# Folding each warp patch in half before its row sum

### What is the reference?

```python
hmid = relu(conv1x1(u, w_f1, b_f1))
flow = conv1x1(hmid, w_f2, b_f2)            # 32 heads x 2
value = conv1x1(u, w_v, b_v)                # 32 heads x 4 channels
px = mod(((gx + 1.0) * Wi - 1.0) * 0.5, Wi) # grid = base grid + flow
py = mod(((gy + 1.0) * Hi - 1.0) * 0.5, Hi)
out = gather(y0i, x0i) * w00 + gather(y0i, x1i) * w01 \
    + gather(y1i, x0i) * w10 + gather(y1i, x1i) * w11
x = x + out
```

### What was edited?

After a round's product is in `prod`, a new addition adds the second 18 rows of each head onto the first 18, in place. VectorE waits for it on a new semaphore, and the sum then reads 18 rows of 4 channels per head, where it read 36.

```diff
+        folded = sem("folded")
...
                     dve.wait_ge(prod_ready, n + 1)
+                    rows = prod[:, q % 2, :].rearrange("p (h e) -> p h e", e=YW * CI)
+                    half = YW * CI // 2
+                    dve.tensor_tensor(rows[:, :, 0:half], rows[:, :, 0:half], rows[:, :, half:], ALU.add
+                                      ).then_inc(folded, 1)
+                    dve.wait_ge(folded, n + 1)
                     dve.tensor_reduce(warped[:, k, u, heads, :],
-                                      prod[:, q % 2, :].rearrange("p (h y c) -> p h c y", y=YW, c=CI), X, ALU.add
+                                      rows[:, :, 0:half].rearrange("p h (y c) -> p h c y", c=CI), X, ALU.add
                                       ).then_inc(reduced, 1)
```

### Where does the old version spend its time?

One profiled execution on the slowest core, in us unless ns is written; L12 is line 12 of the kernel. 1 busy time (PEld: TensorE's weight loads), 2 busy tenths in 40 slices (PEclk: granted clock), 3 DMA queues, 4 the chain that ended last, 5 costly groups with the idle time before them and its releaser, 6 DMA issues.

```text
span 24255.6 us, 356846 instructions
## 1 busy us (share of the span) xinstructions
PE 16870.3 (70%) x75816; PEld 11606.1 (48%) x75816; DVE 18118.5 (75%) x37463; ACT 9226.7 (38%) x24331; POOL 12076.1 (50%) x12390
## 2 busy tenths in 40 slices
PE   5777533777777777777667774337777767777777
PEld 4555422544444454444445553334444444544444
DVE  5444523999999999999854445239999979999998
ACT  2333211444444444444333332124444434444444
POOL 0000000777777777777600000017777777777777
PEclk8888766888888988888878887668888888888888
DMA  2000255222222222222210003542222222222222
GB/s 79 25 26 26 99 162 142 36 36 36 36 36 35 36 36 36 36 36 36 50 57 26 26 25 114 161 130 36 36 36 35 35 31 35 35 36 35 36 36 32
DMA packets 3363110, 1233.49 MB, mean 51 GB/s; under 512 B 2154915, under 2 KB 3336998, under 8 KB 3353894
## 3 DMA queue, kind: packets, MB, share of 16 engines
q1 hardware_dynamic: 2966310, 1122.68, 19.3%
q0 software_dynamic: 395776, 102.11, 4.9%
HBM read 758.52 MB, written 464.91 MB: 50 GB/s over the span
## 4 chain that ended last, share of the span: by engine, by line
DVE 44%; issue 18%; PE 16%; DMA 8%; SPq 6%; POOL 4%; ACT 3%; DVEq 1%; ACTq 0%; POOLq 0%
DVE space_a L995 12%; DVE warped L1007 11%; PE banks L1095 6%; SPq L485 4%; POOL near L629 4%; DMA space_b<-in_x 3%; DVE space_a L906 3%; DMA space_a<-x_scratch 3%; DMA near<-neighbour_table,idx 2%; PE bank L1144 2%; DVE space_a L1028 2%; PE bank L1136 2%; PE bank L1090 2%; DVE space_b L1036 2%; PE banks L1232 1%
## 5 line engine op out<-in xcount | busy, mean ns | idle before, releaser
L629 POOL DMA_INDIRECT near<-neighbour_table,idx x12288 | 11991.4, 976 | 12138.5 <-issue 12040.4
L1232 PE MATMUL banks<-space_b,hx 128*128 128x288 f32 x20480 | 6965.4, 468 | 3829.8 <-DVE space_a L995 2994.8
L1392 ACT ACTIVATE hx<-bank,x_bias_t 128x128 f32<-128x128 f32 x10240 | 3198.5, 363 | 8926.5 <-PE bank L1221 8891.1
L1232 PEld LDWEIGHTS banks<-space_b,hx 128*128 128x128 f32 x20480 | 3947.5, 214 | 5068.0 <-issue 3186.2
L1007 DVE TENSOR_REDUCE warped<-space_a 128x16 f32<-128x576 f32 x5120 | 6005.2, 1173 | 18.9
L995 DVE TENSOR_TENSOR space_a<-banks,space_a 128x576 f32<-128x576 f32 x5120 | 3819.4, 746 | 1232.8 <-issue 1033.1
L1221 PE MATMUL bank<-hmid,wrep 128*128 128x128 f32 x20480 | 3997.5, 322 | 0.0
L1221 PEld LDWEIGHTS bank<-hmid,wrep 128*128 128x128 f32 x20480 | 2952.0, 208 | 689.3 <-issue 163.0
L1397 ACT ACTIVATE hx<-hx 128x256 f32<-128x256 f32 x5120 | 2133.9, 417 | 161.9
L1153 PE MATMUL banks<-wv,space_a 128*128 128x128 f32 x4096 | 775.8, 371 | 1636.7 <-DVE entries L812 1625.4
L1095 PE MATMUL banks<-space_b,win 128*128 128x256 f32 x4096 | 1403.9, 504 | 321.5 <-ACT space_b L1293 321.5
(11 more groups left out here) (133 smaller groups left out, 17504.6 us busy)
## 6 DMA issues: line engine op xcount, KB each, us to landing
neighbour_table<-entries SPq DMA_DIRECT2D x2048, 128.0 KB, 2.0
space_b<-window_table SPq DMA_DIRECT2D x5120, 48.0 KB
near<-neighbour_table,idx POOLq DMA_INDIRECT x12368, 2.3
space_a<-in_x SPq DMA_DIRECT2D x32, 2048.0 KB, 7.7
space_b<-in_x SPq DMA_DIRECT2D x256, 256.0 KB, 2.8
x_scratch<-space_b SPq DMA_DIRECT2D x256, 256.0 KB, 2.2
space_a<-x_scratch SPq DMA_DIRECT2D x32, 2048.0 KB, 7.5
space_a<-x_scratch SPq DMA_DIRECT2D x128, 512.0 KB, 3.6
```

Of the source, the lines that this page charges most:

```text
L629: pool.indirect_dma_start(near[:, k, u, h, :], None, tables[b][h // TH], bass.IndirectOffsetOnAxis(idx[:, k, u, h:h + 1], 0)).then_inc(gat ...
L1232: ins = nc.tensor.matmul(pair_bank[q % 2][:, j, 0:2 * YW * CI].rearrange("p (a y) -> p a y", a=2), hx[:, q % 2, j, :], win_v[:, k, g * CP ...
L1392: ins = nc.scalar.activation(hx[:, q % 2, j, :], bank[q % 2][:, j * P:(j + 1) * P], ACT.Abs, bias=x_bias_t[:, k, g * CP + j:g * CP + j + 1 ...
```

### How fast was the old version?

| | before |
|---|---|
| median of 3 runs | 24242.18 us (24239.47 to 24242.24) |
| span of the profiled execution (its time outside the profiler is not recorded) | 24255.6 us |
| VectorE busy | 18118.5 us (75%) |
| GpSimd busy | 12076.1 us (50%) |
| TensorE busy | 16870.3 us (70%) |
| ScalarE busy | 9226.7 us (38%) |
| 8000 to 8100 us, in the warp stage of image 0: VectorE / GpSimd / TensorE busy | 90.34 / 75.93 / 76.78 us |

### What happened to the run time?

The edit hardly moved the run time (+0.22%).

The changed kernel takes 24291.86 us (median of 15 runs, 24285.45 to 24299.76), the kernel before 24240.78 us (15 runs, 24234.38 to 24247.08). The ratio is 1.0022, with a 95% interval of 1.0014 to 1.0029: 51 us slower. I had forecast 200 us. A gather is one of GpSimd's indirect DMA instructions into `near`, and it is called held where it takes longer than its usual 0.94 us.)

The account below looks back on a forecast made before the run. The prediction took GpSimd's gathers to bound the warp stage, with VectorE's savings only lengthening idle time. About 0.2 ms of added gather delay, on 24240 us for unchanged gathers, gave 24440 us, range 24230 to 24610 us.

Parts of the forecast that it names:

- That GpSimd, not VectorE, sets the pace of the warp stage: Warp stage: 48 gathers of 1.28 us make a unit 61.3 us, 256 units 15.7 ms, while VectorE has slack.
- What a round costs on VectorE: VectorE, each round: sum falls from 1173 ns to 0.6 to 0.65 us, addition takes about 0.45 us; round about unchanged.
- That an operation with two SBUF operands holds back gathers: GpSimd's gathers: such a VectorE operation keeps GpSimd from SBUF until it ends; one gather took 1.27 us, usually 0.94.
- The size of the term: Gather delay from the additions, 9 us per unit in short pieces: half the existing 0.44 ms, about 0.2 ms.
- The way to the other side: Warp stage: additions this short delay no gather, time stays 24240 us; chance of a time within 0.2%: 0.28.

### Why was the prediction right in direction and wrong in size?

**The main cause.** The kernel is 51 us slower because its gathers are 52.1 us longer in sum (12043.5 against 11991.4 us of GpSimd time), and they are longer because the new additions read two operands in SBUF, which holds back a gather that starts under the addition until the addition ends. That costs 142 us; the older VectorE operations, which now meet the gathers at other places, hold them for 90 us less than before, and 52 us are left. With an operation of one SBUF operand in the addition's place, 428 ns long for 451, the kernel took 24147.3 us for 24291.9. That run shows the 142 us; that it is the change of place that took the 90 us is argued from the assignment and from the runs that only moved operations.

**That GpSimd, not VectorE, sets the pace of the warp stage: right.** I had put a unit at 48 gathers and their gaps, 61.3 us. Between 5000 and 11600 us GpSimd had no gap but the 0.30 us between two gathers. Of the 6.95 us that VectorE was idle at the end of one unit, though, only part was spent until the gathers had landed; 2.73 us came behind that. With the addition left out and the sum at half its rows, VectorE was busy 2494 us less than in the kernel before, and the kernel took 24338.5 us, more than either.

**What a round costs on VectorE: right.** The sum of 288 elements was put at 0.6 to 0.65 us and took 0.67, slightly more (I had read sums of 320 elements as 0.67 us each from a row that merges two that overlap; they take 0.71); the addition was put at 0.45 and took 0.451. From start to start the two take 0.485 and 0.585 us, 1.07 us together, where the old sum took 1.09 (medians). Nothing of that reached the end, as forecast.

**That an operation with two SBUF operands holds back gathers: right, and now shown.** A held gather ends 0.82 us after the operation's end. The 163 gathers that started 0.10 to 0.15 us behind the one-operand operation took 945 ns in the median, the 167 at that place behind the addition 1147. The Trainium skill, SBUF — State Buffer, section "Who interferes with whom", says that a VectorE instruction with two SBUF inputs contends with a GpSimd instruction that reads SBUF, and that a reduction does not on this chip. The runs agree on both: 1333 gathers end about 0.82 us behind the end of an addition, 141.7 us in sum, and practically none so behind a sum. The same section of the Trainium skill reports a probe in which a tensor_tensor did not stall a DMA. The gathers here, whose indices lie in SBUF, are held by it, and for them the measurement decides.

**The size of the term: wrong, and this is the step that failed.** I took half of the 0.44 ms of delay that the kernel before already had, about 0.2 ms: VectorE had some 12 us per unit of operations with two SBUF operands, the change adds 9 us, and I marked that down for their shortness. The step left no room for a change in the delay that was there. It was two terms:

- The additions hold gathers for 142 us, not 200. An addition of 0.45 us holds a gather only where it starts less than about 0.33 us ahead of it, and then for what is left of it. A free gather takes 0.94 us and a held one ends 0.82 us after the operation, so an operation that ends less than 0.12 us after the gather's start costs nothing.
- The older operations hold them for less than before, 327 against 416 us. I had taken that delay for a constant. It isn't one: from round 8 on, VectorE's products fell at nearly fixed places in the gathers' rhythm of 1.25 us, unit after unit (the middle half of them within 40 ns, but for the last round), and a change in the length of every round moved them. With the sum halved and nothing added the older delay was 514 us. With an operation of one SBUF operand and 0.59 us, which itself holds nothing, added in the tenth of the 20 rounds of each unit of the kernel before, it was 509 us and the time 87 us longer.

142 - 90 = 52 us is what the trace has, and 51 us what the runs have. That the direction came out right is in part luck: over the seven kernels the delay by older operations went from 327 to 514 us, and the forecast had no term for it. With 509 us of it in place of 327, additions that hold 142 us would have made the kernel 235 us slower, as an estimate: 142 + 509 - 416.

**The way to the other side: wrong.** I held it possible that short additions delay nothing, since an operation of 0.42 us with two SBUF operands, begun at 8001.62 us in the kernel before, did not delay the gather begun at 8001.56 us. That gather had started 0.06 us before the operation. The 66 gathers that started up to 0.05 us before an addition took 946.5 ns in the median too, while those that started 0.05 to 0.10 us after one took 1198. The example told of the place, not of the length.

**The range** of 24230 to 24610 us held the time, near its lower end; the likeliest time was 148 us too high.

What stays open is why the older operations hold exactly as much as they do in each kernel: a replay with one rule for all of them promised 70 us from a start of each unit 0.8 us later, and one of 0.51 us brought 14 us, which can't be told from nothing. The assignment by end times is also mine, not the profile's, though its 142 us for the additions is what the one-operand run gave back (134 us of gather time, 144.5 us in all, of which some 11 us lie outside the gathers and are not explained). And no run here does the whole sum with one SBUF operand.

### What carries over to other kernels?

Where one engine works without a gap, take from another only what it waits for; work taken off an engine that waits buys idle time. Before adding a VectorE operation beside a stream of GpSimd gathers, count its SBUF operands: with two, a gather that starts under it waits for its end; with one, a sum held nothing here, while some casts and scalar operations did. And where two engines run in step, a change of a few tenths of a microsecond anywhere in the loop can move the time by 90 us in 24000, so compare the length of the gathers in the two traces before crediting or blaming the operation that was changed.

### What did the runs show of the hardware that I had not expected?

- The delay depends on place to within tens of nanoseconds, and the places come back: a start 0.51 us later left the products from round 8 on within 20 ns, in the median, of where they had been against the gathers, and operations of 0.29 and 0.59 us in round 9 left those from round 12 on within 30 ns.
- Starting first doesn't always save a gather. With the sum halved and nothing added, 58 of the gathers that end 0.8 us behind the four predicated copies had started before the first copy, by up to 0.06 us, and were held through all four, to about 1.53 us.
- Operations with one SBUF operand can hold gathers too, by the match of ends: a cast of 256 elements that takes 284 ns stands behind 242 gathers and 20.4 us in the kernel before, and a scalar operation of 256 elements behind 250 gathers and 15.1 us in the changed one. The sums of 576 elements and 1173 ns stand behind none. The same section of the Trainium skill, SBUF — State Buffer, "Who interferes with whom", has copies and casts among those that can take the shared ports, and the reduction as one that cannot.
- VectorE begins every second unit some 3 us later after the last gather's start than the others (5.57 against 2.50 us, medians), in the kernel before. I take it for the turn of its loop, which comes every second unit. From the chain of waits of that kernel:

```profile
8017.84 2.21 DMA near<-neighbour_table,idx
8020.21 2.73 issue
8023.17 0.08 DVE space_a L995
```

The 2.73 us come after the gather has landed. They cost nothing here, because GpSimd is at work on the next unit's gathers meanwhile and has no gap.
